# Part of the first expert quad's products and Gelu pieces placed before step 0 of a routed feed-forward kernel

**Profile.** How to read it: one execution, slowest core, us unless ns; L and a number is a source line. 1 busy time by engine, 2 the same in 40 slices (tenths; PEclk the granted TensorE clock), 3 DMA queues, 4 the chain that set the end, 5 groups by cost and what they waited for, 6 DMA issues and landing times.

```text
span 488.5 us, 23430 instructions
## 1 busy us (share of the span) xinstructions
PE 359.3 (74%) x9713; PEld 266.5 (55%) x9713; DVE 432.3 (88%) x2701; ACT 245.4 (50%) x402; POOL 243.5 (50%) x341
## 2 busy tenths in 40 slices
PE   5979858137877778778777887687688778687565
PEld 3445544015545466447655674467356747487555
DVE  2458986999999869999999999989999999999993
ACT  2897664354555534364556445545464456242233
POOL 1023350453529461828382969262929483969030
PEclk9979956767595977797599768877797598867579
DMA  8900000000000000000000000000000000000001
GB/s 241 192 3 1 1 1 0 1 1 3 4 2 5 3 3 4 5 2 5 25 5 3 3 26 3 5 3 26 3 4 4 25 5 3 4 26 4 3 25 44
DMA packets 7658, 8.90 MB, mean 18 GB/s; under 512 B 896, under 2 KB 6912, under 8 KB 7424
## 3 DMA queue, kind: packets, MB, share of 16 engines
q1 hardware_dynamic: 6976, 7.34, 5.8%
q10 hardware_dynamic: 576, 0.07, 0.1%
HBM read 5.31 MB, written 2.10 MB: 15 GB/s over the span
## 4 chain that ended last, share of the span: by engine, by line
DVE 37%; PE 29%; issue 12%; POOL 5%; ACT 3%; DVEq 0%; ACTq 0%; POOLq 0%
PE psum L993 10%; DVE idx L659 7%; PE psum L946 7%; PE psum L980 6%; DVE vals L651 5%; DVE picked L684 5%; DVE arena L718 5%; DVE arena L714 4%; PE psum L926 4%; DVE arena L708 3%; POOL arena L308 2%; DVE top L665 2%; PE psum L918 1%; DVE words L672 1%; POOL code L278 1%
## 5 line engine op out<-in xcount | busy, mean ns | idle before, releaser
L946 PE MATMUL psum<-arena 64*64 64x16 f16 x7424 | 88.3, 182 | 61.0 <-issue 55.3
L946 PEld LDWEIGHTS psum<-arena 64*64 64x64 f16 x7424 | 81.2, 120 | 79.1 <-issue 73.6
L993 PE MATMUL psum<-ko,arena 64*128 64x128 f32 x1024 | 92.2, 358 | 1.9 <-issue 1.9
L993 PEld LDWEIGHTS psum<-ko,arena 64*128 64x128 f32 x1024 | 88.8, 269 | 2.9 <-issue 2.5
L659 DVE FIND_INDEX8 idx<-vals,sims 128x8 uint32<-128x32 f32 x512 | 82.6, 186 | 0.0
L714 DVE TENSOR_TENSOR arena<-iota,listsT 128x4096 f16<-128x4096 f16 x32 | 75.5, 2359 | 0.0
L980 PE MATMUL psum<-x1T,trn 128*64 128x256 f32 x512 | 65.6, 410 | 13.1 <-ACT arena L461 12.4
L308 POOL TENSOR_TENSOR arena<-arena 128x512 f32<-128x512 f32 x56 | 69.6, 1276 | 0.0
L980 PEld LDWEIGHTS psum<-x1T,trn 128*64 128x64 f32 x512 | 35.1, 146 | 49.7 <-ACT arena L461 25.4
L256 POOL TENSOR_TENSOR cand<-vals 128x128 f32<-128x128 f32 x16 | 9.4, 587 | 104.5 <-DVE vals L651 104.5
L453 ACT ACTIVATE arena<-psum 128x1024 f32<-128x1024 f32 x29 | 29.5, 1017 | 60.8 <-PE psum L946 60.8
(11 more groups left out here) (126 smaller groups left out, 570.2 us busy)
## 6 DMA issues: line engine op xcount, KB each, us to landing
x<-in_L_attn_x_dram SPq DMA_DIRECT2D x8, 256.0 KB, 5.6
out_dram<-nat SPq DMA_DIRECT2D x7, 256.0 KB, 2.5
ko<-in_L_ffn_key_out_dram SPq DMA_DIRECT2D x2, 512.0 KB, 9.9
nat<-in_L_ffn_key_in_dram SPq DMA_DIRECT2D x2, 256.0 KB, 10.1
nat<-in_L_ffn_keys_dram SPq DMA_DIRECT2D x2, 128.0 KB, 5.5
out_dram<-nat SPq DMA_DIRECT2D x2, 128.0 KB, 1.7
nat<-in_L_attn_W_delta_dram SPq DMA_DIRECT2D x1, 64.0 KB, 2.8
nat<-in_L_attn_W_in_dram SPq DMA_DIRECT2D x1, 64.0 KB, 2.7
```

Source lines behind the costliest of these rows:

```text
L946: end = pe.matmul(psum[64 * e:64 * e + 64, at:at + NJ], hotx[rows, g, :, e], hotw[rows, part, g, :, e], start=(part == 0), stop=(part == 1))
L993: end = pe.matmul(y2[:, e, m % 2] if m < NS - 1 else y_last[:, e], gl[rows, m % GL, j, :], ko[rows, j, :], start=(j == 0), stop=(j == NJ - 1))
```

**Timings so far.**

- median of 3 runs: 490.32 us (487.49 to 490.91)
- profiled execution: time, span: 490.44 us, 488.5 us
- granted TensorE clock, mean: 0.787
- VectorE (DVE) busy: 432.3 us, 88%
- TensorE (PE) busy: 359.3 us, 74%
- ScalarE (ACT) busy: 245.4 us, 50%
- GpSimd (POOL) busy: 243.5 us, 50%

**Computes.**

```python
x = layernorm(x + recurrence(x))                       # 4096 tokens of 128
xn = (x - mean) * rsqrt(var + eps) * gamma + beta      # over all tokens
q = (xn @ w_q.T)                                       # 2 halves, 8 heads, 128
sim = einsum('pbnhd,hkpd->pbnhk', q, keys)             # 32 scores a half and head
s, i = top_k(sim, 8)                                   # in each half
scores, pk = top_k(sx[..., :, None] + sy[..., None, :], 8)
idx = take_along_axis(ix * 32 + iy, pk)                # 8 of 1024 experts a head
o = einsum('bnd,bnhkd->bnhk', x, key_in[idx])
o = gelu(o) * softmax(scores)
x = layernorm(x + einsum('bnhk,bnhkd->bnd', o, key_out[idx]))
```

**Patch.**

`experts_in` is moved up in TensorE's program, unchanged. Piece 0 of the first quad's products is made between the transposes of chunks 5 and 6 of x1, piece 1 ahead of the scores of step 0, and pieces 2 to 7 behind the scores of step 1 (`scores(1)` moves ahead of the loop with them). On ScalarE, Gelu pieces 0 to 3 stand behind `normed(1)`, then the copies of the second pair's scores, Gelu pieces 4 and 5, and only then the first exponentials; pieces 6 and 7 stay in step 1. The signs of step 0 move ahead of `normed(2)`, those of step 1 from between the Gelu pieces to before them.

```diff
@@ ScalarE @@
-            def gelus(q):
+            def gelus(q, first=0, last=JR):
                 wait(act, "y2_mm", q * 2 - 4)
-                for r in range(JR):
-                    if r == 2:
+                for r in range(first, last):
+                    if r == 2 and q > 0:
                         signs(GELU_STEP[q])
                     wait(act, "g_mm", q * JR + (r + 1))
...
             normed(0)
             sims_out(0)
             normed(1)
+            gelus(0, 0, 4)
+            sims_out(1)
+            gelus(0, 4, 6)
             for m in range(NS):
...
                 low_halves(m)
+                if m == 0:
+                    signs(0)
...
-                if m + 1 < NS:
+                if 1 <= m < NS - 1:
                     sims_out(m + 1)
                 if m + 2 < NS:
                     normed(m + 2)
-                if m in GELU_STEP:
+                if m == GELU_STEP[0]:
+                    signs(m)
+                    gelus(0, 6)
+                elif m in GELU_STEP:
                     gelus(GELU_STEP.index(m))
...
-                if m < NS - 1 and m not in GELU_STEP:
+                if 0 < m < NS - 1 and m not in GELU_STEP:
                     signs(m)
@@ TensorE @@
+            def experts_in(q, first=0, last=JR):
+                tokens = x1T[:, q * CW:(q + 1) * CW].rearrange("d (m e p) -> d e m p", m=2, e=2)
+                for r in range(first, last):
+                    wait(pe, "gelu_done", q * JR + r - 1)
+                    for b in range(2):
+                        for e in range(2):
+                            end = pe.matmul(b_g[r % 2][64 * e:64 * e + 64, b * SW:(b + 1) * SW],
+                                            trn[:, 9 + r, 64 * b:64 * b + 64], tokens[:, e], start=True, stop=True)
+                    end.then_inc(s["g_mm"], 1)
+
             for c in range(NCH):
...
+                if c == 6:
+
+                    pe.wait_ge(s["x1T_evac"], 1)
+                    pe.wait_ge(s["w_evac"], 5)
+                    experts_in(0, 0, 1)
                 wait(pe, "bst_done", c + 1 - RING)
                 for t in range(CH):
                     end = pe.transpose(b_x1T[c % RING][:, t * P:(t + 1) * P], x1[:, c * CH + t, :], ident[:, :])
...
-            pe.wait_ge(s["w_evac"], 5)
-            experts_in(0, 0, 2)
+            experts_in(0, 1, 2)
             scores(0)
+            scores(1)
+            experts_in(0, 2)
             for m in range(NS):
...
-                if m + 1 < NS:
+                if 1 <= m < NS - 1:
                     scores(m + 1)
-                if m in GELU_STEP:
-                    experts_in(GELU_STEP.index(m), 2 if m == GELU_STEP[0] else 0)
+                if m in GELU_STEP[1:]:
+                    experts_in(GELU_STEP.index(m))
```

More of the change, by code:

```diff
@@ L972, in quarters @@
                     end.then_inc(s["q_mm"], 1)
[L974 to L982, removed]
             def experts_out(m):
```

**Forecast.** VectorE was taken to set the pace from 83.75 us, and before that the chain from x1's transposes to the first scores. 490.3 + 0.8 (later start) - 0.3 (earlier scatters) = 490.8 us, range 488.0 to 493.8.

**Effect.** New time over old: 1.0099, so slower.

The changed kernel took 494.35 us, the median of 14 runs, against 488.52 us for the kernel before beside it; the ratio is 1.0099 (95% interval 1.0066 to 1.0132). The ratio compares fast runs alone and is not the quotient of the two medians: those of 500.12 and 721.01 us, and one of 494.90 us of the kernel before, are left out. Measured a second time it was 1.005 (1.0014 to 1.0086). So the change costs half a per cent by one measurement and one per cent by the other. The profiled execution took 494.39 us with a span of 492.3 us, 3.8 us more than the 488.5 us of before. VectorE's busy time is the same (431.9 us against 432.3): it does not work more, it works later.

The account below looks back on a forecast made before the run.

Parts of the forecast that it names:

- The moved piece delays the normed tile by about 1.8 us: Start chain: one product group ahead of the last two chunks' transposes; normed tile at about 82.8 instead of 81.0 us.
- The scores then start about 1 us later: First scores: held to about 81.8 us by products before, now to 82.8 by the tile; VectorE starts 1.0 to 1.1 later.
- TensorE's denser work brings the full clock sooner and gives back 0.3 us: TensorE at the start: full clock a little sooner, taken as 0.3 us, leaving a net loss of 0.8 us.
- The second tile's scores reach VectorE between 91.5 and 93.2 us: ScalarE: a 1.28 us table load and four 0.60 us Gelu pieces precede these scores, needed at about 94; no cost.
- The Gelu pieces cost nothing: ScalarE ahead of the pack: exponentials and signs end between 95.8 and 98.9 us, wanted at about 97; no cost booked.
- What leaves step 1 gives nothing back, and the rest only 0.3 us: Step 1 loses six pieces, about 5 us, without VectorE gain; earlier scatters trim its 4.0 us turned-lists wait by 0.3.
- The strongest way to a faster end: First scatter 5 us earlier, lists of steps 3 and 4 forward, 4.0 us wait three quarters shorter: 488.1 us.
- the cost of the Gelu pieces and their table loads by themselves: Experiments' rival, ahead of the exponentials: pack of step 0 at least 1.5 us later, ratio 1.004 to 1.008; no chance given.
- a loss in the steps behind step 0: Experiments' rival: lower clock in later steps, pack on time yet ratio 1.006 or more; no chance given.

**Why the prediction of a small loss was right in direction and short in size.**

The forecast was a loss of 0.5 us, from 490.3 to 490.8 us, with a range of 488.0 to 493.8. The measured loss is 2.4 and 4.8 us (0.5% and 0.99% of 488.5 us), in the direction forecast but five to ten times its size. The range reached up to a loss of 3.5 us; the measured 494.35 us lie 0.55 us above it. That the loss stayed within one per cent is partly luck: the first interval reaches 1.32%.

Three instructions matter here. The maxima are VectorE's first work on the scores, so they wait for TensorE's scores. The signs are made by ScalarE. The pack is VectorE's instruction that packs signs and codes into words, so it waits for the signs.

**Main cause.** TensorE's clock fell in a wait that the change had made, and the change had also put ScalarE's path to the signs behind the slow matmuls. With piece 0 of the products between the transposes of x1, TensorE finished piece 1 early and then stood idle for 1.85 us ahead of the first scores. The granted clock was 1.00 before that wait and 0.50 behind it, that is 2.4 and 1.2 GHz, and the scores of steps 0 and 1 took 3.78 us each instead of 2.20 and 1.98. The first maxima came 0.73 us later by that, on top of the later start of the scores. ScalarE waited 2.94 us for the next products ahead of its Gelu pieces, and VectorE waited 1.41 us for the signs. With that wait filled by repeated products, and nothing else different, the clock stayed at 1.00, the scores took 1.98 us, and the kernel's ratio to the one before was 0.9974 (0.9936 to 1.0011), against 1.0099 (1.0066 to 1.0132) and, measured again, 1.005 (1.0014 to 1.0086) for the change. With piece 0 alone put back behind the transposes it was 0.998 (0.9945 to 1.0015).

The Trainium skill, "TensorE: Matmul & The Clock Gate", section "HAM oscillation — how this bites in real kernels", describes the pattern for a kernel whose matmuls wait for a DMA: a burst of matmuls, a wait, and then matmuls that start at the lower clock again. On that order the traces here agree: the scores of a step took 3.78 us behind the open wait and 1.98 with it filled. The waits in the page's example are some 3 to 5 us long, while here the clock fell in one of 1.85 us; there the measurement decides.

**Step by step.**

- *The moved piece delays the normed tile by about 1.8 us.* It held. The tile (`normed`, which the scores need) started at 82.47 us against 80.36, and this execution was already 0.26 us later at a common instruction ahead of everything that was changed, which leaves 1.85.
- *The scores then start about 1 us later, since the products no longer hold them up.* It held: 83.17 us against 81.74, less the 0.26, is 1.17 us.
- *TensorE's denser work brings the full clock sooner and gives back 0.3 us.* This step failed. The clock did rise sooner, near 79.1 us against 82.2, and piece 1 took 1.08 us. But the gain fell into a wait, and the clock was gone when the scores came. That the denser work raised it sooner is not shown either: with piece 0 put back it rose near 76.8 us. The first maxima started 1.90 us later by the same count instead of 0.8: 1.17 from the later start, 0.73 from the slower scores of its first tile.
- *The second tile's scores reach VectorE between 91.5 and 93.2 us, ahead of a need at about 94.* The times missed and the cost did not: their copies on ScalarE began only at 94.82 us, the first ended at about 95.4, and VectorE took it at 95.55 without a wait.
- *The Gelu pieces cost nothing, because the exponentials and signs end between 95.8 and 98.9 us and the pack wants them at about 97.* This step failed. The late end lay 1.9 us behind the need, yet it was given a price of zero. The signs ended at 99.92 us (99.48 and 0.44), a microsecond behind even that late end, since products and scores ran at the lower clock. VectorE was ready at 98.61 us and waited 1.41 us for them.
- *What leaves step 1 gives nothing back, and the rest only 0.3 us, by a shorter wait for the turned lists.* The first part held: VectorE was busy 11.00 of 11.00 us there before and after. The delay at the start was also there at the end, in two executions of two: the pack of step 0 was 3.87 and 2.89 us late, that of step 15 3.82 and 2.92. This is no rule of the kernel: in four traces of its variants the distance between the same two instructions moved by -1.3 to +4.7 us. The wait of 4.0 us for the turned lists near 180 us stayed at 4.0, so the 0.3 us booked for it did not come.
- *The strongest way to a faster end, an earlier first scatter that shortens that wait by three quarters.* It did not come about. The first scatter started at 115.16 us instead of 116.64, only 1.5 us sooner and not 5, since it waits for VectorE's one-hot factors, which were 3.9 us late.

The account of the profiled 3.87 us at the pack: 0.26 from the later start, 1.17 from the later scores, 0.73 from the slower first tile, about 0.22 because the second half of the scores (its copy ended at 87.59 us) came after the maxima of the first, 1.41 for the signs; 0.08 is left over. Without the 0.26 the change costs 3.6 us here, 0.7% of 488.5, in between the two measured ratios.

**Neither half alone.** With piece 0 moved alone the ratio was 1.0009 (0.9972 to 1.0045), although the scores ran at the lower clock there too (2.87 and 3.78 us): in that kernel the Gelu pieces are still in step 1, and VectorE did not wait for the signs. Its one trace is of an execution of 497.49 us, long for that kernel (median 491.44). With the Gelu pieces in front alone it was 0.998. Only together is there a loss that can be told from zero, though the interval of the moved piece alone overlaps that of the change's second measurement. Of the rivals, the cost of the Gelu pieces and their table loads by themselves, and a loss in the steps behind step 0, were both excluded by that 0.998 (0.9945 to 1.0015), as far as they would be over 0.15%.

**What stays open.** When the clock rises differs between executions with the same instructions up to 75 us: near 76.1 and 76.8 us in two traces, 77.8 and 78.0 in two, 79.1 and 79.4 in two, and 82.2 in that of the kernel before. In one of these, the second of the changed kernel, it had also been up from 71.2 to 74.6 us. The Trainium skill, "TensorE: Matmul & The Clock Gate", section "What you observe", says of the rise under sustained matmuls that it shifts by about half a microsecond from run to run. These traces, where TensorE has waits, agree that it shifts, but by 6 us. It means that a trace's first few microseconds here are partly chance, and that what the kernel before does in a typical execution is not known from its one trace. What length of wait loses the clock is not settled. Of two waits of about 1.1 us, one (1.11 us, ahead of the scores with piece 0 put back) left it at 1.00, and behind the other (1.14 us, ahead of transposes in the second trace of the changed kernel) it fell to 0.50. Later in that same trace it stayed at 1.00 through a wait of 2.23 us ahead of 222.71 us. And the filled wait gained more by time (1.2% between 1.0099 and 0.9974, and 0.8% from 1.005) than by the trace at the pack (2.65 us from the common mark, 0.5%); the intervals leave room for that, and where more than 0.5% would come from was not shown. The late rise in the trace of the kernel before may be part of it: with the wait filled the pack was still 0.96 us later from the mark than in that trace, and yet the runs were no slower.

**What to carry to other kernels.**

Moving work on TensorE may open a short wait, and what stands behind it can then run at half the clock: price a change on TensorE by the wait that it opens as well as by the work that it moves. If a forecast of one step is a range and the need lies within it, book the part that sticks out; here 1.41 us of a sum that said zero. And when the bottleneck engine is busy without a gap, work taken off the other engines in that stretch bought nothing here, while a late first input delayed it at once. What of such a delay is left at the end is read from many runs and not from one trace.

**What the runs showed of the hardware.**

After a wait of 1.85 to 1.96 us between matmuls the granted clock was 0.50 in three executions out of three, in two of them by the time the matmuls went on, in one about 1 us later; with the same wait filled it stayed at 1.00 in two of two. Waits of 1.23 us between the scores of steps 0 and 1 left the clock as it was, at either level, in seven of seven. But the length of one wait alone does not decide. In the second trace of the changed kernel the clock fell near 74.6 us, behind waits of only 1.37 and 1.14 us with 1.09 us of matmuls between them. Later in that trace it stayed at 1.00 through a wait of 2.23 us that had some 7 us of matmuls without a gap ahead of it:

```profile
218.94 1.55 PE L969 MATMUL psum<-arena 64*64 64x16 f16 x165
222.71 0.94 PE L969 MATMUL psum<-arena 64*64 64x16 f16 x91 [2.23 <-issue]
```

The same eight matmul instructions of one piece took 1.98 us at the lower level and 1.08 at the higher, so a piece of work on TensorE has two prices, and which one holds is set by what stands ahead of it.
